# A graph network's pair passes: weight ring of eight instead of six, gates seven pairs ahead instead of five

## What was changed

One constant becomes eight. `GATE_LEAD`, which is derived from it, becomes seven. The tile `weights` has eight slots before and after, and the ring of pair gates is eight deep in both.

```diff
-W_RING = 6
+W_RING = 8
```

## The program it belongs to

```python
h = gcn_conv(relu(layernorm(x)), src, dst, ones, W1, b1)   # sum over a node's edges of normed rows
h = h / max(norm(h), 1e-12)
ev  = sigmoid(h[src] @ We1[:H] + h[dst] @ We1[H:] + be1)   # one gate for each edge
na  = relu(segment_sum(ev * h[src], dst) @ Wn1 + bn1)
ev2 = sigmoid(na[src] @ We2[:H] + na[dst] @ We2[H:] + be2)
g   = relu(segment_sum(ev2 * na[src], dst) @ Wn1 + bn1)
out = x + gcn_conv(g, src, dst, ev2, W2, b2)
```

## The kernel as it stood

| | before |
|---|---|
| median of three runs | 3307.77 us (3303.97 to 3312.18) |
| the profiled execution's own time, its span | 3304.2 us, 3302.4 us |
| granted TensorE clock, mean | 0.947 |
| busy share: PE, DVE, ACT, POOL | 80%, 64%, 52%, 53% |
| pass two, start of the first to start of the last pair weights on DVE | 1032.2 to 1708.1 us |
| pass three, the same | 1816.6 to 2558.9 us |
| pass four, the same | 2617.8 to 3280.9 us |
| TensorE busy in 1250 to 1500 us, of 250 us | 175.36 us, DVE 161.47, ACT 138.47 |
| TensorE busy in 1880 to 2560 us, of 680 us | 678.72 us, DVE 468.46, ACT 316.25 |
| TensorE busy in 2610 to 3290 us, of 680 us | 480.85 us, DVE 452.67, ACT 245.79 |
| a pair's matmul (L1170), mean | 341 ns |

### One profiled run, no edit

One profiled execution on the slowest core, in us unless ns is written; L12 is line 12 of the kernel. 1 busy time (PEld: TensorE's weight loads), 2 busy tenths in 40 slices (PEclk: granted clock), 3 DMA queues, 4 the chain that ended last, 5 costly groups with the idle time before them and its releaser, 6 DMA issues.

```text
span 3302.4 us, 63524 instructions
## 1 busy us (share of the span) xinstructions
PE 2636.5 (80%) x16470; PEld 2261.7 (68%) x16470; DVE 2120.5 (64%) x6712; ACT 1719.6 (52%) x3864; POOL 1739.2 (53%) x1812
## 2 busy tenths in 40 slices
PE   0777778888896777677789999999999777677766
PEld 0444448888884666666688788888888566666665
DVE  5677775655525666666674666666666466676667
ACT  7466656666665555555564444444444433333334
POOL 4365565555215666666610666666661366666661
PEclk9798989999998989999999999999999889998998
DMA  4244455555523333333322444444442433333333
GB/s 115 95 163 175 176 178 193 195 207 194 199 104 100 100 100 106 108 99 101 99 79 76 144 133 135 129 128 135 137 135 80 145 100 101 113 99 105 109 100 96
DMA packets 185628, 419.87 MB, mean 127 GB/s; under 512 B 36655, under 2 KB 136700, under 8 KB 175533
## 3 DMA queue, kind: packets, MB, share of 16 engines
q10 hardware_dynamic: 83703, 244.23, 20.9%
q0 software_dynamic: 61472, 140.49, 15.5%
q1 hardware_dynamic: 40118, 31.23, 3.0%
HBM read 311.35 MB, written 102.16 MB: 125 GB/s over the span
## 4 chain that ended last, share of the span: by engine, by line
PE 69%; issue 12%; DVE 9%; ACT 3%; ACTq 2%; another core or an unknown queue 2%; DMA 1%; POOL 1%; DVEq 1%; SPq 0%; POOLq 0%
PE ps L1179 23%; PE ps_high L1170 17%; PE ps L1110 8%; PE ps_high L1179 6%; PE ps_high L1127 4%; PE ps L1090 3%; PE ps_high L1122 2%; ACT tab_area L799 2%; PE ps_high L1259 1%; DVE acc L1657 1%; DVE acc L1659 1%; DVE weights L1625 1%; DVE tab_area L1583 1%; PE ps L1292 1%
## 5 line engine op out<-in xcount | busy, mean ns | idle before, releaser
L632 POOL DMA_INDIRECT rows<-table,edge_src x1664 | 1645.3, 989 | 1230.0 <-SPq L530 674.5
L1179 PE MATMUL ps<-tab_area,acc 128*128 128x129 f32 (+2 forms) x6370 | 1052.3, 313 | 11.8 <-DVE acc L1638 7.3
L1170 PE MATMUL ps_high<-rows,weights 128*128 x2784 | 657.0, 341 | 389.9 <-issue 246.2
L1179 PEld LDWEIGHTS ps<-tab_area,acc 128*128 128x128 f32 x6370 | 927.0, 204 | 57.7 <-DVE acc L1638 9.4
L1170 PEld LDWEIGHTS ps_high<-rows,weights 128*128 128x128 f32 x2784 | 469.4, 200 | 507.1 <-issue 301.0
L900 ACT ACTIVATE step<-xbuf,rows 128x128 f32 x928 | 353.9, 393 | 660.2 <-PE ps_high L1170 333.7
L1638 DVE TENSOR_TENSOR acc<-acc,ps_high 128x258 f32 (+1 forms) x938 | 330.8, 353 | 366.4 <-PE ps_high L1170 219.6
L799 ACT ACTIVATE tab_area<-ps_high x816 | 403.6, 495 | 238.2 <-PE ps_high L1127 169.5
L1110 PE MATMUL ps<-acc 128*128 128x128 f32 x2450 | 338.0, 282 | 42.2 <-issue 20.1
L1110 PEld LDWEIGHTS ps<-acc 128*128 128x128 f32 x2450 | 312.3, 197 | 49.8 <-issue 40.4
L1569 DVE TENSOR_TENSOR xbuf<-xbuf,ps 128x128 f32 x489 | 138.6, 284 | 293.4 <-PE ps L1090 206.8
(11 more groups left out here) (249 smaller groups left out, 3049.1 us busy)
## 6 DMA issues: line engine op xcount, KB each, us to landing
acc<-counts ACTq DMA_DIRECT2D x105, 1120.0 KB
counts<-tab_area ACTq DMA_DIRECT2D x51, 1568.0 KB
acc<-counts ACTq DMA_DIRECT2D x25, 1568.0 KB
rows<-table,edge_src POOLq DMA_INDIRECT x1664
table<-tab_area SPq DMA_DIRECT2D x6, 903.0 KB, 4.6
table<-acc SPq DMA_DIRECT2D x7, 448.0 KB, 4.2
table<-tab_area SPq DMA_DIRECT2D x6, 455.0 KB, 3.9
table<-tab_area SPq DMA_DIRECT2D x6, 448.0 KB, 3.0
```

Source lines behind the costliest of these rows:

```text
L632: nc.gpsimd.indirect_dma_start(rows[:, t % UNROLL, 0:row_floats[k]], None, tables[k], bass.IndirectOffsetOnAxis(ap=edge_src[:, t:t + 1], a ...
L1170: nc.tensor.matmul(ps[DENSE_BANKS + m % PAIR_BANKS][:, 0:WIDTH[k]], weights[:, m % W_RING, :], rows[:, bass.ds(known["slots"][m % UNROLL], ...
L1179: ins = nc.tensor.matmul(dense_sum(k, j), gate_blocks[:, n % S_RING, j * PART:(j + 1) * PART], table[:, h, 0:WIDTH[k]], start=(h == 0 and ...
```

## Expected

Passes two to four bound the kernel, with ACT, DVE and TensorE side by side, waiting for each other in pass two and TensorE almost wholly busy in pass three. The sum 14 + 2 - 3 = +13 us led to 3320 us, range 3300 to 3350.

## Measured

New time over old: 1.0045, so close to no change.

| | before | after |
|---|---|---|
| median of 14 runs each | 3305.53 us (3295.68 to 3312.18) | 3316.88 us (3310.98 to 3331.36) |
| ratio, with its 95% interval | | 1.0045 [1.003, 1.006] |
| the profiled execution's own time, its span | 3304.2 us, 3302.4 us | 3317.54 us, 3315.7 us |
| granted TensorE clock, mean | 0.947 | 0.944 |
| pass two, start of first to start of last pair weights | 675.9 us | 681.9 us |

The kernel became slower by 0.45%, clear of its interval. The ratio is that of the means, which lie 14.9 us apart; the medians lie 11.35 us apart (0.34%). In the two profiled executions 13.3 us were lost, and passes two and three lost 6.0 + 7.5 = 13.5 us. Pass four makes no pair gates on ACT and lost 0.6 us. The split by pass comes from one profiled execution of each kernel.

What follows compares the result with a forecast made beforehand.

Steps and rivals of the forecast that it cites:

- the gates had little to give: Pair gates on ACT: DVE waited for them only 4.1 us and 2.2 us, so a deeper ring gains little.
- the 3 us in the sum: DVE's waits for pair gates: the gain from the deeper ring, entered as -3 us.
- ACT's own wait for pairs does not loosen: ACT's pair gates: gate m + 7 waits for the same finished pair as gate m + 5 did; no size given.
- the announcement would become the last wait: SyncE's tile announcement: with lead seven it needs one pair more than ACT's own wait; ACT's 77.7 us of waits grow.
- one more pair's delay in some 40% of pass two's 245 steps: Announcement: one more pair, about 0.35 us, and a relay of about the same, in some 40% of 245 steps.
- 14 us: Pass two: 245 x 0.4 x 0.7 x 0.2, a fifth of the announcement's delay reaching the end.
- Pass three was to hide nearly all of its delay behind a busy TensorE: Pass three: TensorE almost wholly busy, so nearly all of the announcement's delay is hidden; no us of its own.
- The start of a pass: Two pass starts: two more gates, 1.27 us each, before the third dense block; some 1 us shows twice, +2 us.
- The way to the other side: Whole kernel: announcement never last, all 6.3 us of DVE's waits go, 3301 us; faster by over 0.3% had chance 0.12.

## Afterwards

### Why the prediction was right: the time as forecast, its terms less so

The main cause of the slowdown is SyncE's announcement of gathered tiles. It waits until the pairs before the tile six earlier are done, so a gate seven pairs ahead asks for an announcement that waits for a pair still to be computed. ACT's queue stands still there, the dense gates behind it come late, DVE's dense block after them, and then the next weights. Rows that had not landed were not the reason: SyncE waited 5.3 us for them in passes two and three, and 657.8 us for finished pairs. With the gates seven ahead but the announcement eight tiles behind, the kernel took 3283.77 us against 3282.32 us before (ratio 1.0006, interval 0.9988 to 1.0025); with the gates five ahead as before but the announcement four tiles behind, 3299.62 us (ratio 1.005, interval 1.0031 to 1.007), the slowdown of the change without the change.

- That the gates had little to give was right, and it was even less than the 3 us in the sum: DVE waited 6.3 us for pair gates before and 5.9 us after.
- That ACT's own wait for pairs does not loosen, since lead and ring grow together, follows from the code. With the ring of eight and the lead held at five, so that this wait did loosen, it fell from 333.7 to 25.3 us and the time did not change (ratio 0.9988, interval 0.9972 to 1.0004): it was not the limit.
- That the announcement would become the last wait was right, and it is what the runs turned on. It ended 44 of ACT's waits before and 283 after, 77.7 us and 460.9 us. The forecast had one more pair's delay in some 40% of pass two's 245 steps, 98 of them; the announcement ended 85 more waits there, and 154 more in pass three.
- The terms were mis-sized. A delay of 0.7 us in each of those 98 steps, of which a fifth reaches the end in pass two, was to make 14 us; pass two grew by 6.0 us in one profile each, and there TensorE's idle time did not grow (191.9 to 189.0 us) while its busy time did (484.3 to 493.2 us), so that no row carries the delay to the end of this pass. The size is uncertain too: in the kernels where ACT's waits for the announcement stayed below 120 us, pass two took from 660.0 to 675.9 us.
- Pass three was to hide nearly all of its delay behind a busy TensorE, and it grew by 7.5 us, more than pass two. That growth is firm: without the many waits for the announcement pass three took 742.3 to 744.1 us in five kernels, with them 749.8 us, and 752.0 us with the gates five ahead and the announcement four tiles behind. TensorE was busy 99% of pass three before the change, and that was read as cover. It hid most of the delay (DVE's waits for dense gates grew by about 100 us), but a saturated engine hides delay only as far as its input is ready ahead of time, and what gets through adds to its time in full. Here DVE weighs only two pairs ahead, and TensorE's idle time in the pass rose from 6.1 to 11.2 us.
- That the sum came out is luck: the errors of the two terms offset each other. The forecast sum was +13 us, the two profiled executions differ by 13.3 us, the medians by 11.35 us and the means by 14.9 us. The range began at 3300 us, so it also held the time of the kernel before; what the result bears out is the sign and the size of the step.
- The start of a pass was given 2 us. The extra gates delay the fifth pair of pass two by 2.5 us, and by the 17th pair nothing of it is left.
- The way to the other side (the announcement is never last, 3301 us) did not happen; the depth of the ring, tried alone, was harmless (3279.78 us against 3284.03 us before on the same chip, ratio 0.9988).

### What to carry to other kernels

In this kernel the lead on an in-order queue was bounded by a relay upstream of it, and not only by the ring that it fills. So before making an engine work further ahead, list what each of its waits waits for in turn, and compare the distances. Where a lead of N asks for something that is released by work less than N back (seven against six here, and five against four), the queue waits for work that is not done yet, and what stands behind in the queue waits with it; a lead equal to the distance was not tried. And test a distance by changing only the distance: a shifted table start cost more here than the effect that was looked for.

### What the runs showed of the hardware that was not expected

SyncE's load of sixteen registers from one row of on-chip memory took 0.97 us at the start that the kernel used, and 3.27 us (up to 3.6 us in some passes, each a median of 26) from a start eight bytes further on; the same loads back at a start a multiple of 64 bytes away from the old one took 0.97 us again. With 26 such loads in a pass, an estimated (3.27 - 0.97) x 26 = 60 us of loading were added to SyncE's queue, which announces tiles and frees slots. On one chip, in one profile each, pass one took 782.4 us (first to last block of weights) with short loads and 802.7 us with long ones, and pass four 657.9 and 672.3 us. With the loads at their old alignment the slow ratios fell, from 1.0132 to 1.0006 with the announcement eight tiles behind and the gates seven ahead, and from 1.0225 to 1.005 with the announcement four tiles behind and the gates five ahead. The Trainium skill, page "Runtime: NRT & Kernel Launch", section "Instruction fetch mechanics", gives about 200 ns for each register of such a load, even in bulk: 3.27 us / 16 = 204 ns agrees with the shifted loads, 0.97 us / 16 = 61 ns of the others does not, and there the measurement decides. No run here tells which alignment exactly is needed, as only one shift was tried.
